# A three-phase schedule, combine weights broadcast by DMA, and attention scores taken twice

## The chip, the cores and the metric

The kernel runs on one core of one Trainium2 chip. The metric is the device time of one execution in microseconds (us). The kernel before has a median of 363.55 us over three runs (361.71 to 364.38).

## The reference

Four batches of 512 tokens, 128 wide, float32. Both layernorms have no learned scale; the FFN half is applied twice, with the same weights.

```python
    x = x + 0.5 * _L0_ffn_ref(_layernorm(x), gate_kernel, gate_bias, w_gate, w_up, w_down, sw_gate, sw_up, sw_down)
    x = x + _L0_attn_ref(_layernorm(x), Wq, Wk, Wv, Wf, bf)
    x = x + 0.5 * _L0_ffn_ref(_layernorm(x), ...)
```

The FFN routes each token to 4 of 16 experts of 64 hidden columns, but all experts are computed and weighted by a matrix `combine` that is zero where an expert was not chosen; a shared expert of 128 columns is added:

```python
        combine = jnp.einsum('nke,nk->ne', onehot, topk_weight)
        inter = jax.nn.silu(g) * u
        y_e = jnp.einsum('enm,emh->enh', inter, w_down)
        y = jnp.einsum('ne,enh->nh', combine, y_e)
```

The attention has 16 heads of 8 for the queries, one head of 8 shared for keys and values, and a band: a query sees keys at most 32 positions away. The softmax subtracts each row's maximum.

## The kernel before, in words

There are eight FFN units: four batches before the attention, four after it. A unit is 512 tokens and nine chunks of 128 hidden columns: chunks 0 to 7 hold two experts each, chunk 8 is the shared one. Tokens lie along the free axis, hidden columns on the partitions. Gate and up products are each three fp32r matmuls of 128x512 (`xt_hi`, `xt_lo` with `wg_hi`, `wg_lo`: L925 to L927). SiLU(g)*u is made of a tanh on ScalarE (L473), then `(tanh+1)*g` (`sg`, L782) and `0.5*sg*u` (`gu`, L796) on VectorE.

The combine weights of a unit are `comb`, [tokens, experts]; PE transposes them into `comb_t` and spreads two experts' rows over 64 partitions each by one matmul per chunk with a constant selector `sel` (L1038), into PSUM. In the units that run alone, ScalarE copies that to `c_sb` (L543), and GpSimd multiplies (`hid`, L384); the down projection is one fp32 matmul (L964). In units that run beside attention, VectorE multiplies from PSUM (L806), GpSimd splits the product (`hid_hi` L393, `hid_lo` L396), and the down projection is three fp32r matmuls (L959 to L961).

Units 0 and 1 run alone, units 2 to 5 run tick by tick beside the attention of batch u-2, units 6 and 7 run alone. The order of every engine is written out by small tables (`CHUNK_TICKS`, `DOWNS`, `ROUTE_ATTN`, `ROUTE_ALONE`). The routing is 23 small steps on VectorE (L625 to L684) spread over a unit. Attention goes in blocks of 64 queries: per block and head group a mask matmul (L1111) and a score matmul (L1113) with queries on the partitions, a maximum over the keys on VectorE (`neg_max`, L812), an exponential of 128x128 with that maximum as its bias on ScalarE (L492, 256 of them), 256 PE transposes (L1070), copies out of PSUM on ScalarE (`prob_t`, L484), the weighted values (L1080), and the normalisation and projection.

Two helpers recur: `wait(eng, s, ...)` waits for a semaphore count; `.then_inc(s, 1)` raises it when the instruction is done. DMAs before the change are the loads at the start and the five stores of `out`, all from SP's queue.

Of the kernel before, what the change touches and what calls it, by code (L numbers as in the profile page):

```python
# [5 lines left out]
ALU = mybir.AluOpType  # L15
# [4 lines left out]
BF16 = mybir.dt.bfloat16  # L20

P = 128
# [7 lines left out]
QB = 64  # L30
NBLK = SEQ // QB
# [3 lines left out]
LAG = 2  # L35


TICKS = NBLK + 3
CHUNK_TICKS = [0, 1, 2, 3, 5, 6, 7, 9, 10]


X_COLUMNS = {True: 4, False: 2}
LOGITS = {True: 4, False: 3}
XA_COLUMNS = {True: 8, False: 6}


Y_DONE = {True: 1, False: 0}
Y_ROWS = {True: 2, False: 1}
X_ADD = {True: 3, False: 1}
X_NORM = {True: 0, False: 0}  # L50
XA_NORM = {True: 3, False: 3}

DOWNS = {True: {3: (0,), 4: (1, 2), 5: (3,), 6: (4,), 8: (5,), 10: (6,)}, False: {e: (e - 2,) for e in range(2, CH)}}
HIDS = 5
ROUTE_STEPS = 23

ROUTE_ATTN = {5: (1, 2, 2), 6: (1, 2, 2), 7: (1, 2, 1), 8: (2, 2, 2), 9: (1, 1, 1), 10: (0, 0, 0)}
ROUTE_ALONE = {4: (1, 2, 2), 5: (1, 2, 2), 6: (1, 2, 2), 7: (1, 2, 2), 8: (1, 2, 0)}
PICKED = -1e30
ALONE = {0: 0, 1: 1, UNITS - 2: 2, UNITS - 1: 3}  # L60


def key_start(i):

    return min(max(QB * i - WINDOW, 0), SEQ - P)


def mask_kind(i):
    return 0 if i == 0 else 2 if i == NBLK - 1 else 1


def macaron(nc, x, wg, wu, wd, gk, gbias, wq, wk, wv, wf, bias_in, ones_in, ident_in, mask_in, sel_in, tri_in,
            beta_in, out):
    ctx = ExitStack()
    with ctx:
# [6 lines left out]
        def sem(name):  # L82
            return ctx.enter_context(nc.semaphore(name))


        X = sb("X", [P, UNITS, NT, D])
        wg_raw = sb("wg_raw", [P, CH * P])
        wu_raw = sb("wu_raw", [P, CH * P])
        wg_hi, wg_lo = sb("wg_hi", [P, CH * P], F32R), sb("wg_lo", [P, CH * P], F32R)
        wu_hi, wu_lo = sb("wu_hi", [P, CH * P], F32R), sb("wu_lo", [P, CH * P], F32R)  # L90
        wd_sb = sb("wd_sb", [P, CH, D])
        wd_hi, wd_lo = sb("wd_hi", [P, CH, D], F32R), sb("wd_lo", [P, CH, D], F32R)
# [3 lines left out]
        wq_raw = sb("wq_raw", [P, D])  # L96
        wq_scaled = sb("wq_scaled", [P, D])
        wk_raw = sb("wk_raw", [P, HD])
        wv_raw = sb("wv_raw", [P, HD])
        wq_hi, wq_lo = sb("wq_hi", [P, 4, P], F32R), sb("wq_lo", [P, 4, P], F32R)  # L100
        wk_hi, wk_lo = sb("wk_hi", [P, P], F32R), sb("wk_lo", [P, P], F32R)
        wv_parts = sb("wv_parts", [P, 2, HD], F32R)
        v_lo = sb("v_lo", [P, NBLK, HD])
        wf_sb = sb("wf_sb", [P, D])
# [3 lines left out]
        ident_bf = sb("ident_bf", [P, P], BF16)  # L108
        mask_raw = sb("mask_raw", [P, 3, P])
        mask = sb("mask", [P, 3, P], BF16)  # L110
        sel_raw = sb("sel_raw", [P, NP2, P])
        sel = sb("sel", [P, NP2, P], F32R)
        tri = sb("tri", [P, GROUPS, GROUPS])
        beta = sb("beta", [P, 2])
        half = sb("half", [P, NT])
        eps = sb("eps", [P, NT])
        one = sb("one", [P, 1])
        pause = sb("pause", [P, 1])
        pool_pause = sb("pool_pause", [P, NT])


        stats = sb("stats", [P, NT, 6])
        mv = sb("mv", [P, NT, 2])
        amv = sb("amv", [P, NT, 2])
        var_eps = sb("var_eps", [P, NT])
        rstd = sb("rstd", [P, NT])
        x_centred = sb("x_centred", [P, NT, D])
        xn = sb("xn", [P, NT, D])
        axn = sb("axn", [P, NT, D])
        xt_next_hi, xt_next_lo = sb("xt_next_hi", [P, SEQ], F32R), sb("xt_next_lo", [P, SEQ], F32R)  # L130
        xt_hi, xt_lo = sb("xt_hi", [P, SEQ], F32R), sb("xt_lo", [P, SEQ], F32R)
        xa_hi, xa_lo = sb("xa_hi", [P, SEQ], F32R), sb("xa_lo", [P, SEQ], F32R)
        r_exp = sb("r_exp", [P, NT, E])
        r_logit_lo = sb("r_logit_lo", [P, NT, E])
        r_logit = sb("r_logit", [P, NT, E])
        r_den = sb("r_den", [P, NT, E])
        r_score = sb("r_score", [P, NT, E])
        r_choice = sb("r_choice", [P, NT, E])
        r_pair = sb("r_pair", [P, NT * GROUPS, 6])
        r_group = sb("r_group", [P, NT, GROUPS])  # L140
        r_gt = sb("r_gt", [P, NT, GROUPS, GROUPS])
        r_eq = sb("r_eq", [P, NT, GROUPS, GROUPS])
        r_eq_tri = sb("r_eq_tri", [P, NT, GROUPS, GROUPS])
        r_before = sb("r_before", [P, NT, GROUPS, GROUPS])
# [5 lines left out]
        r_sum = sb("r_sum", [P, NT])  # L150
        r_sum_eps = sb("r_sum_eps", [P, NT])
        r_inv = sb("r_inv", [P, NT])
        r_comb = sb("r_comb", [P, NT, E])
        comb = sb("comb", [P, NT, P])
        comb_t = sb("comb_t", [P, SEQ], F32R)


        th = sb("th", [P, 2, SEQ])
        sg = sb("sg", [P, 2, SEQ])
        gu = sb("gu", [P, 2, SEQ])  # L160
        c_sb = sb("c_sb", [P, 2, SEQ])
        hid = sb("hid", [P, HIDS, SEQ])
        hid_hi, hid_lo = sb("hid_hi", [P, HIDS, SEQ], F32R), sb("hid_lo", [P, HIDS, SEQ], F32R)
# [3 lines left out]
        qk_hi = sb("qk_hi", [P, 2, SEQ], F32R)  # L167
        q_rep = sb("q_rep", [P, 2, NBLK, 2, QB], F32R)
        k_all = sb("k_all", [P, SEQ], F32R)
        k_diag = sb("k_diag", [P, 4, SEQ], F32R)  # L170
        v_one = sb("v_one", [P, NBLK, 32])
        neg_max = sb("neg_max", [P, 8])
        prob = sb("prob", [P, 2, 8, P])
        prob_t = sb("prob_t", [P, 2, 8, P])
        o_inv = sb("o_inv", [P, 8])
        o_norm = sb("o_norm", [P, 8, HD])
        o_raw = sb("o_raw", [P, 2 * P])
        o_t = sb("o_t", [P, SEQ])


        pG, pU, pA, pY = ps("pG", [P, SEQ]), ps("pU", [P, SEQ]), ps("pA", [P, SEQ]), ps("pY", [P, SEQ])
        pS0, pS1, pT, pO = ps("pS0", [P, SEQ]), ps("pS1", [P, SEQ]), ps("pT", [P, SEQ]), ps("pO", [P, SEQ])
        BACK = 2 * P
        qk_banks = [pS1, pT, pO, pS1, pS0]
        k_bank, v_bank = pS1, pT


        x_in = [sem(f"x_in{b}") for b in range(NB)]
        ident_loaded, const_in, wg_in, wu_in, wd_in, attn_w_in, route_in, out_done = (
            sem(n) for n in ("ident_loaded", "const_in", "wg_in", "wu_in", "wd_in", "attn_w_in", "route_in",  # L190
                             "out_done"))
        zeroed, consts_ready = sem("zeroed"), sem("consts_ready")
        w_hi_done, w_lo_done, w_lo_late = sem("w_hi_done"), sem("w_lo_done"), sem("w_lo_late")
        wq_scaled_done, attn_hi_done, attn_lo_done = sem("wq_scaled_done"), sem("attn_hi_done"), sem("attn_lo_done")
        bias_hi_done, bias_lo_done = sem("bias_hi_done"), sem("bias_lo_done")
        first_centred = sem("first_centred")
        stats_done, mv_done, eps_done, rstd_done, centred_done, xn_done = (
            sem(n) for n in ("stats_done", "mv_done", "eps_done", "rstd_done", "centred_done", "xn_done"))
        astats_done, amv_done, aeps_done, arstd_done, acentred_done, axn_done = (
            sem(n) for n in ("astats_done", "amv_done", "aeps_done", "arstd_done", "acentred_done", "axn_done"))  # L200
        xt_psum, xt_hi_done, xt_lo_done = sem("xt_psum"), sem("xt_hi_done"), sem("xt_lo_done")
        xa_psum, xa_hi_done, xa_lo_done = sem("xa_psum"), sem("xa_hi_done"), sem("xa_lo_done")
        logits_psum, logits_lo_done, logits_done = sem("logits_psum"), sem("logits_lo_done"), sem("logits_done")
# [1082 lines left out]
```

## Time and profile before

| | |
|---|---|
| median of the runs | 363.55 us |
| the profiled execution | 364.09 us |
| its span | 362.3 us |
| PE busy | 334.4 us, 92% |
| VectorE (DVE) busy | 278.9 us, 77% |
| ScalarE (ACT) busy | 236.3 us, 65% |
| GpSimd (POOL) busy | 172.2 us, 48% |
| DMA, share of 16 engines (hardware queue) | 4.3% |

The profiled execution stands 1.8 us above its span, which is the time around the first and last instruction, and 0.5 us above the median. Busy times are sums over instructions; PE's are modelled, since matmuls overlap. PEclk in a table of windows is the TensorE clock that was granted, as a share of full speed. A starting time in a timeline is counted from the span's start; the distance between two starts of back-to-back instructions is what one costs its engine.

### The profile page before, as it was taken

How to read it: one execution, taken by the hardware profiler on the slowest of the kernel's cores; microseconds unless marked ns; L12 is line 12 of the kernel's file. 1: busy time of each engine (PE TensorE's matmuls, PEld its weight loads, DVE VectorE, ACT ScalarE, POOL GpSimd, SP SyncE). 2: the span in 40 equal slices, each digit the busy share in tenths (PEclk: the TensorE clock that was granted, in tenths of full speed). 3: DMA queues.
4: the chain of work that ended last, by engine and by line, in shares of the span. 5: the costliest groups of instructions: out<-in, count | busy, mean ns of one | idle time of the engine just before them, and what ended most of it. 6: DMA issues, size and time to landing. Idle time of an engine off the chain costs nothing.

```text
span 362.3 us, 6327 instructions
## 1 busy us (share of the span) xinstructions
PE 334.4 (92%) x1760; PEld 225.7 (62%) x1760; DVE 278.9 (77%) x757; ACT 236.3 (65%) x626; POOL 172.2 (48%) x171
## 2 busy tenths in 40 slices
PE   6969879799999999999999999999999989996995
PEld 2657457456676568766657767557767646764762
DVE  3866977999869957878957987967986965689552
ACT  3535625345888866888875898875788874642641
POOL 4445374723862523872522863424760425743451
PEclk9869989989999999999999999999999999999999
DMA  6600000000000000000000000000010000100101
GB/s 220 203 1 0 3 0 0 2 2 0 0 2 1 3 0 2 2 2 0 4 0 0 0 0 0 0 0 2 0 31 2 2 0 2 29 1 1 32 0 29
DMA packets 6439, 5.21 MB, mean 14 GB/s; under 512 B 1162, under 2 KB 5900, under 8 KB 6412
## 3 DMA queue, kind: packets, MB, share of 16 engines
q1 hardware_dynamic: 6412, 4.89, 4.3%
q8 instruction: 12, 0.20, 0.2%
q14 instruction: 15, 0.12, 0.1%
HBM read 3.84 MB, written 1.05 MB: 13 GB/s over the span
## 4 chain that ended last, share of the span: by engine, by line
PE 71%; DVE 13%; ACT 10%; issue 5%; POOL 1%; DVEq 0%; ACTq 0%; POOLq 0%
PE pT L1070 7%; PE pY L964 5%; PE pO L1080 4%; ACT prob L492 4%; PE pA L1038 4%; PE pU L925 3%; PE pS L1113 3%; PE pS L1111 3%; PE pU L926 3%; PE pU L927 3%; PE pG L925 3%; PE pS L925 3%; PE pG L926 3%; PE pG L927 3%; PE pS L927 2%
## 5 line engine op out<-in xcount | busy, mean ns | idle before, releaser
L393 POOL TENSOR_TENSOR hid_hi<-hid,one 128x512 fp32r<-128x512 f32 x36 | 37.6, 1044 | 90.0 <-DVE hid L806 85.7
L492 ACT ACTIVATE prob<-pS,neg_max 128x128 f32<-128x128 f32 x256 | 73.2, 378 | 5.4 <-DVE neg_max L812 4.6
L384 POOL TENSOR_TENSOR hid<-gu,c_sb 128x512 f32<-128x512 f32 x32 | 41.1, 1285 | 43.4 <-ACT c_sb L543 26.0
L812 DVE TENSOR_REDUCE neg_max<-pS 128x4 f32<-128x512 f32 x64 | 43.8, 684 | 9.2 <-PE pS L1113 8.7
L473 ACT ACTIVATE th<-pG 128x512 f32<-128x512 f32 x54 | 32.6, 604 | 27.6 <-PE pG L927 26.7
L396 POOL TENSOR_TENSOR hid_lo<-hid,hid_hi 128x512 fp32r<-128x512 f32 x36 | 46.3, 1285 | 2.8
L782 DVE SCALAR_TENSOR_TENSOR sg<-th,pG 128x512 f32<-128x512 f32 x54 | 36.5, 676 | 14.2 <-ACT th L473 14.1
L484 ACT ACTIVATE prob_t<-pT 128x512 f32<-128x512 f32 x64 | 38.9, 608 | 11.8 <-PE pT L1070 11.8
L1070 PE MATMUL pT<-ident,prob 128*128 128x128 f32 x256 | 38.9, 274 | 5.4 <-ACT prob_t L484 5.4
L964 PE MATMUL pY<-hid,wd_sb 128*128 128x512 f32 x72 | 37.8, 619 | 0.4 <-POOL hid L384 0.4
L1113 PE MATMUL pS<-k_diag,q_rep 128*128 128x512 f32 x64 | 37.2, 582 | 0.0
L1070 PEld LDWEIGHTS pT<-ident,prob 128*128 128x128 f32 x256 | 29.7, 140 | 11.8 <-ACT prob L492 7.2
L796 DVE SCALAR_TENSOR_TENSOR gu<-sg,pU 128x512 f32<-128x512 f32 x48 | 32.9, 685 | 1.9 <-issue 0.9
L925 PE MATMUL pG<-xt_hi,wg_hi 128*128 128x512 f32 x54 | 28.9, 535 | 3.0 <-DVE xt_lo L723 2.8
L1111 PE MATMUL pS<-mask,ident_bf 128*128 128x512 bf16 x64 | 24.8, 387 | 0.0
L925 PE MATMUL pU<-xt_hi,wu_hi 128*128 128x512 f32 x54 | 24.3, 450 | 0.0
L1038 PE MATMUL pA<-comb_t,sel 128*128 128x512 f32 x48 | 22.7, 474 | 0.7 <-ACT comb_t L499 0.7
L806 DVE TENSOR_TENSOR hid<-gu,pA 128x512 f32<-128x512 f32 x32 | 21.9, 683 | 1.3 <-issue 0.8
L926 PE MATMUL pG<-xt_hi,wg_lo 128*128 128x512 f32 x54 | 21.8, 404 | 0.0
L926 PE MATMUL pU<-xt_hi,wu_lo 128*128 128x512 f32 x54 | 21.8, 403 | 0.0
L927 PE MATMUL pG<-xt_lo,wg_hi 128*128 128x512 f32 x54 | 21.7, 402 | 0.0
L927 PE MATMUL pU<-xt_lo,wu_hi 128*128 128x512 f32 x54 | 21.5, 399 | 0.0
(217 smaller groups left out, 785.5 us busy)
## 6 DMA issues: line engine op xcount, KB each, us to landing
X<-x SPq DMA_DIRECT2D x4, 256.0 KB, 7.8
out<-X SPq DMA_DIRECT2D x3, 256.0 KB, 2.3
wg_raw<-wg SPq DMA_DIRECT2D x1, 576.0 KB, 3.6
wu_raw<-wu SPq DMA_DIRECT2D x1, 576.0 KB, 4.8
wd_sb<-wd SPq DMA_DIRECT2D x1, 576.0 KB, 7.3
sel_raw<-sel_in SPq DMA_DIRECT2D x1, 512.0 KB, 6.2
out<-X SPq DMA_DIRECT2D x2, 128.0 KB, 1.9
mask_raw<-mask_in SPq DMA_DIRECT2D x1, 192.0 KB
```

Of the source, the lines that this page charges most:

```text
L384: pool.tensor_tensor(hid[:, e % HIDS, :], gu[:, e % 2, :], c_sb[:, e % 2, :], ALU.mult)\
L393: pool.tensor_tensor(hid_hi[:, e % HIDS, :], hid[:, e % HIDS, :], one[:].to_broadcast([P, SEQ]), ALU.mult).then_inc(hid_hi_done, 1)
L396: pool.tensor_tensor(hid_lo[:, e % HIDS, :], hid[:, e % HIDS, :], hid_hi[:, e % HIDS, :].bitcast(F32), ALU.subtract).then_inc(hid_lo_done, 1)
L484: act.activation(prob_t[:, i % 2, 4 * h:4 * h + 4, :], pT[:].rearrange("p (s k) -> p s k", s=4), ACT.Copy).then_inc(t_copied, 1)
L492: ins = act.activation(prob[:, i % 2, s, :], (pS0, pS1)[h][:, P * (s % 4):P * (s % 4 + 1)], ACT.Exp, bias=neg_max[:, s:s + 1])
L812: dve.tensor_reduce(neg_max[:, 4 * h:4 * h + 4], (pS0, pS1)[h][:].rearrange("p (s k) -> p s k", s=4), AX.X, ALU.max, negate=True).then_inc ...
L925: pe.matmul(dst, w_hi, x_hi, start=start, stop=False)
L926: pe.matmul(dst, w_lo, x_hi, start=False, stop=False)
L927: return pe.matmul(dst, w_hi, x_lo, start=False, stop=True)
L964: pe.matmul(pY[:], wd_sb[:, e, :], hid[:, e % HIDS, :], start=start, stop=stop).then_inc(down_done, 1)
L1070: ins = pe.transpose(pT[:, P * s:P * (s + 1)], prob[:, i % 2, 4 * h + s, :], ident[:])
L1113: pe.matmul(bank[:], q_rep[:, h, i, :, :].rearrange("p c q -> p (c q)"), k_diag[:, :, ks:ks + P], start=False, stop=True).then_inc(s_psum, 1)
```

## The change

It replaces nearly every engine's program. Phase FFN1 runs the 36 chunks of units 0 to 3 one after the other, phase ATTN runs 16 groups of 128 queries in slots (`t`), phase FFN2 runs the 36 chunks of units 4 to 7. `TIMELINE` is the list of slots; chunk n has its gate and up in slot n, its weighting three slots later, `hid_hi` four, `hid_lo` five and its down projection six slots later.

- The combine weights are stored from `comb_t` to DRAM, and one DMA per chunk brings two of their rows back, each repeated over 64 partitions (`c_all`, eight DMAs of 256 KB per unit, 64 in all). The selector and its matmuls and copies are gone.
- The weighting product is on GpSimd in six chunks of nine and on VectorE in two (`DVE_HID`). `hid_hi` goes to ScalarE, `hid_lo` stays on GpSimd, and the down projection is three fp32r matmuls in every chunk.
- The routing has 21 steps, in five pieces in slots 3 to 7 of a unit for the next unit; in the first unit two routings stand.
- Attention takes the scores twice. Once with queries on the partitions, in blocks of 32 queries and 96 keys, for the maximum only. This maximum is split in two parts, transposed on VectorE and put by two DMAs from GpSimd's queue as two rows under the queries (`q_t`); the second score matmuls have the keys on the partitions, and these two rows subtract the maximum. ScalarE takes the exponential in 128x512 straight into the layout that the weighted values need, so the transposes and their copies are gone. Queries and keys pass through DRAM (`q_dram`, `k_dram`) to be arranged; the masks are extra rows of the operands.
- The normalisation of x moves from GpSimd to ScalarE.

The core of the diff:

```diff
+HID_LAG, HI_LAG, LO_LAG, DOWN_LAG = 3, 4, 5, 6
+RING, HILO, CRING = 8, 3, 8
...
+        for _i, (_a, _b) in enumerate(((0, 4), (4, 8), (8, 12), (12, 16), (16, 21))):
+            ROUTE[(_kind, _s + _i)] = (_r, _a, _b)
...
+DVE_HID = (2, 6)
...
-        sel = sb("sel", [P, NP2, P], F32R)
...
+            def combine_weights(r):
+                sp.wait_ge(comb_t_done, r + 1)
+                sp.dma_start(comb_dram[r % 2], comb_t[:]).then_inc(comb_stored, 16)
+                sp.wait_ge(comb_stored, 16 * (r + 1))
+                for e in range(NP2):
+                    if r > 0:
+                        wait_hid(sp, CH * (r - 1) + e)
+                    sp.dma_start(c_all[:, e], comb_dram[r % 2, 2 * e:2 * e + 2].unsqueeze(1)
+                                 .to_broadcast([2, M, SEQ])).then_inc(c_in[e], 16)
...
+            def hid(n):
+                pool.wait_ge(gu_done, n + 1)
+                pool.wait_ge(c_in[n % CH], 16 * (n // CH + 1))
+                pool.tensor_tensor(ring[:, n % RING], ring[:, n % RING], c_all[:, n % CH], ALU.mult)\
+                    .then_inc(hid_pool, 1)
...
+            def lo(n):
+                pool.wait_ge(hi_done, n + 1)
+                pool.tensor_tensor(hid_lo[:, n % HILO], ring[:, n % RING], hid_hi[:, n % HILO].bitcast(F32),
+                                   ALU.subtract).then_inc(lo_done, 1)
...
+            def max_rows(n):
+                pool.wait_ge(m_t_done, n + 1)
+                wait(pool, st_psum, 4 * (n - 1))
+                for part in range(2):
+                    pool.dma_start(q_t[KQ - 2 + part:KQ - 1 + part, n % 2].bitcast(F32)
+                                   .rearrange("p h t -> p (h t)").rearrange("p (r q) -> p r q", q=32),
+                                   max_t[part:P:2, n % 2]).then_inc(m_in[n % 2], 16)
...
+            def spread_q(a, h):
+                pool.wait_ge(q_stage_in, 64 * (a + 1))
...
+            def exps(n, i):
+                act.wait_ge(st_psum, 4 * n + i + 1)
+                wait(act, pv_psum, n - 1)
+                act.activation(probs[:, n % 2, i], pU[:, i % 2], ACT.Exp).then_inc(exp_done, 1)
...
+            def key_scores(n, i):
+                a, g = divmod(n, G4)
+                b, heads = divmod(i, 2)
+                if i == 0:
+                    pe.wait_ge(q_t_in[n % 2], 16 * (n // 2 + 1))
+                    pe.wait_ge(k_t_in[g], 16 * (a + 1))
+                    pe.wait_ge(m_in[n % 2], 32 * (n // 2 + 1))
...
+                wait(pe, exp_done, 4 * n + i - 1)
+                pe.matmul(pU[:, i % 2], k_t[:, 2 * g + b], q_t[:, n % 2, 8 * heads:8 * heads + 8, 64 * b:64 * (b + 1)],
+                          start=True, stop=True).then_inc(st_psum, 1)
```

SP's queue at the end of its program, in the kernel before: one store of `out` after the other, each waiting for its unit.

```order
L317 DMA wf_sb<-wf 128x128
L318 DMA bias_raw<-bias_in 65x128
L319 DMA ones_raw<-ones_in 65x128
L322 DMA out<-X 128x4x128 x3
L326 DMA out<-X 128x2x128 x2
```

The same queue in the change, for units 4 to 7; the same store and eight loads stand four times in FFN1 too, where the third set has the constants of attention ahead of it:

```order
L296 DMA comb_dram<-comb_t 16x512
L301 DMA c_all<-comb_dram 128x1x512 x8
L296 DMA comb_dram<-comb_t 16x512
L301 DMA c_all<-comb_dram 128x1x512 x8
L358 DMA out<-X 128x4x128
L296 DMA comb_dram<-comb_t 16x512
L301 DMA c_all<-comb_dram 128x1x512 x8
L358 DMA out<-X 128x4x128
```

Thirty-two loads of 256 KB stand where none stood, and each set of eight has a store ahead of it whose landing SP waits for.

GpSimd in the unit alone, before: the normalisation, then eight products, and no split (`pool_pause` is a short filler).

```order
L341 TENSOR_TENSOR var_eps<-mv,eps 128x4
L343 TENSOR_TENSOR rstd<-var_eps,half 128x4
L365 TENSOR_TENSOR x_centred<-X,mv 128x512
L368 TENSOR_TENSOR xn<-x_centred,rstd 128x512
L384 TENSOR_TENSOR hid<-gu,c_sb 128x512 x8
L389 TENSOR_TENSOR pool_pause<-half 128x4
```

GpSimd in a unit of FFN2 in the change (L480 is `hid`, L485 is `hid_lo`):

```order
L459 TENSOR_TENSOR rstd<-var_eps,half 128x4
L462 TENSOR_TENSOR shift<-minus_mean,rstd 128x4
L480 TENSOR_TENSOR ring<-ring,c_all 128x512
L485 TENSOR_TENSOR hid_lo<-ring,hid_hi 128x512
L480 TENSOR_TENSOR ring<-ring,c_all 128x512
L485 TENSOR_TENSOR hid_lo<-ring,hid_hi 128x512 x2
L480 TENSOR_TENSOR ring<-ring,c_all 128x512
L485 TENSOR_TENSOR hid_lo<-ring,hid_hi 128x512 x2
```

The two 128x512 normalisation passes left GpSimd, and a split for every chunk came to it, behind the products in the same queue.

VectorE in a unit of FFN2 in the change, where a piece of the next unit's routing stands ahead of each pair of SiLU products:

```order
L734 TENSOR_TENSOR r_pair<-r_choice 128x16x3
L783 SCALAR_TENSOR_TENSOR ring<-ring,pG 128x512
L787 SCALAR_TENSOR_TENSOR ring<-ring,pU 128x512
L736 TENSOR_TENSOR r_pair<-r_choice 128x16x2
L738 TENSOR_TENSOR r_pair<-r_choice 128x16
L740 TENSOR_REDUCE r_group<-r_pair 128x16
L742 TENSOR_TENSOR r_gt<-r_group 128x64
L783 SCALAR_TENSOR_TENSOR ring<-ring,pG 128x512
L787 SCALAR_TENSOR_TENSOR ring<-ring,pU 128x512
```

Before the change the routing steps stood one or two between two of these products, over five chunks as here.

## Rows read from the trace of the kernel before

**Rows 1.** The page: engines' busy time, and the chain that ended last.

```profile
PE 334.4 (92%) x1760; PEld 225.7 (62%) x1760; DVE 278.9 (77%) x757; ACT 236.3 (65%) x626; POOL 172.2 (48%) x171
...
PE 71%; DVE 13%; ACT 10%; issue 5%; POOL 1%; DVEq 0%; ACTq 0%; POOLq 0%
```

**Rows 2.** Busy time by stretch: units 0, 1, 3, 6, 7 (length, engines, clock, DMA).

```profile
0.00:43.40 43.40, 36.04 (x114) 23.04 (x115) 30.22 (x90) 21.05 (x47) 20.40 (x29) 0.88 0.28 89
43.40:77.60 34.20, 28.97 (x105) 18.84 (x104) 29.35 (x87) 13.27 (x26) 19.50 (x18) 0.90 0.00 1
...
135.90:191.70 55.80, 54.25 (x338) 37.47 (x337) 45.02 (x125) 44.15 (x129) 27.52 (x27) 1.00 0.01 1
...
303.30:328.40 25.10, 24.80 (x110) 18.11 (x111) 18.16 (x43) 13.16 (x25) 14.23 (x13) 1.00 0.04 12
328.40:362.30 33.90, 27.09 (x99) 17.05 (x97) 19.05 (x44) 12.63 (x23) 11.92 (x11) 1.00 0.06 16
```

**Rows 3.** PE's timeline in unit 6: start, duration, instruction.

```profile
318.34 0.39 PE L926 MATMUL pS<-xt_hi,wg_lo 128*128 128x512 f32 x1
318.57 0.39 PE L927 MATMUL pS<-xt_lo,wg_hi 128*128 128x512 f32 x1
```

**Rows 4.** PE's timeline in unit 0, at the lower clock.

```profile
24.45 0.63 PE L927 MATMUL pS<-xt_lo,wu_hi 128*128 128x512 f32 x1
24.88 0.63 PE L1038 MATMUL pT<-comb_t,sel 128*128 128x512 f32 x1
```

**Rows 5.** Costliest groups: busy us, mean ns, idle before and its releaser.

```profile
L492 ACT ACTIVATE prob<-pS,neg_max 128x128 f32<-128x128 f32 x256 | 73.2, 378 | 5.4 <-DVE neg_max L812 4.6
L396 POOL TENSOR_TENSOR hid_lo<-hid,hid_hi 128x512 fp32r<-128x512 f32 x36 | 46.3, 1285 | 2.8
L812 DVE TENSOR_REDUCE neg_max<-pS 128x4 f32<-128x512 f32 x64 | 43.8, 684 | 9.2 <-PE pS L1113 8.7 <-ACT prob L492 0.2
L384 POOL TENSOR_TENSOR hid<-gu,c_sb 128x512 f32<-128x512 f32 x32 | 41.1, 1285 | 43.4 <-ACT c_sb L543 26.0 <-DVE gu L796 16.1 <-issue 1.2
```

**Rows 6.** DVE's timeline in unit 6, routing steps among the SiLU products.

```profile
322.04 0.67 DVE L782 SCALAR_TENSOR_TENSOR sg<-th,pS 128x512 f32<-128x512 f32 x1
...
322.75 0.69 DVE L796 SCALAR_TENSOR_TENSOR gu<-sg,pS 128x512 f32<-128x512 f32 x1
...
323.64 1.25 DVE L642 TENSOR_TENSOR r_gt<-r_group 128x64 f32<-128x64 f32 x1
324.81 0.21 DVE L644 TENSOR_TENSOR r_eq<-r_group 128x64 f32<-128x64 f32 x1
```

**Rows 7.** POOL's timeline in unit 0: two splits back to back.

```profile
13.49 1.01 POOL L356 TENSOR_TENSOR wg_lo<-wg_raw,wg_hi 128x384 fp32r<-128x384 f32 x1
14.46 1.00 POOL L359 TENSOR_TENSOR wu_lo<-wu_raw,wu_hi 128x384 fp32r<-128x384 f32 x1
```

**Rows 8.** DVE's timeline in the same stretch.

```profile
13.52 1.04 DVE L635 TENSOR_TENSOR r_pair<-r_choice 128x32 f32<-128x32 f32 x1
14.47 1.04 DVE L637 TENSOR_TENSOR r_pair<-r_choice 128x16 f32<-128x16 f32 x1
```

**Rows 9.** Busy by stretch: GpSimd idle, short rows loading, long rows loading, after an idle PE.

```profile
15.50:20.10 4.60, 2.10 (x5) 0.57 (x3) 4.02 (x28) 0.40 (x1) 0.00 (x0) 1.00 0.00 0
2.00:3.00 1.00, 1.00 (x2) 0.35 (x2) 0.00 (x0) 0.02 (x1) 0.00 (x0) 1.00 1.01 297
9.00:10.00 1.00, 0.78 (x8) 0.81 (x8) 1.00 (x4) 0.69 (x2) 0.00 (x0) 1.00 1.03 406
...
47.00:50.00 3.00, 2.60 (x7) 2.11 (x8) 2.93 (x13) 0.60 (x1) 1.30 (x2) 0.66 0.00 0
```

**Rows 10.** DMA issues: count, KB each, us to landing.

```profile
X<-x SPq DMA_DIRECT2D x4, 256.0 KB, 7.8
out<-X SPq DMA_DIRECT2D x3, 256.0 KB, 2.3
...
gk_raw<-gk SPq DMA_DIRECT2D x1, 8.0 KB, 1.8
```

More of the change, by code:

```diff
@@ L58 @@
-ROUTE_ALONE = {4: (1, 2, 2), 5: (1, 2, 2), 6: (1, 2, 2), 7: (1, 2, 2), 8: (1, 2, 0)}
-PICKED = -1e30
[L60 to L73, printed above, removed]
+PICKED = -1e30
+MASKED = -2.0 ** 100
+G4 = 4
+NG = NB * G4
+B32, B64 = SEQ // 32, SEQ // 64
@@ new lines, with timeline @@
+W32, W64 = 96, 128
+PAD = 32
+KROW = SEQ + 2 * PAD
+PARTS = 3 * HD
+KQ = 98
+HID_LAG, HI_LAG, LO_LAG, DOWN_LAG = 3, 4, 5, 6
+RING, HILO, CRING = 8, 3, 8
+PASS = NB * CH
+SLOTS = PASS + DOWN_LAG
+FFN1, ATTN, FFN2 = 0, 1, 2
+def timeline():
+    order = [(FFN1, s) for s in range(PASS)]
+    late = [(FFN1, s) for s in range(PASS, SLOTS)]
+    for t in range(NG + 3):
+        order.append((ATTN, t))
+        order += late[2 * t:2 * t + 2]
+    order += [(FFN2, 0), (ATTN, NG + 3)]
+    order += [(FFN2, s) for s in range(1, SLOTS)]
+    return order
@@ new lines, with on_dve, pool_hids, dve_hids @@
+Q_SPREAD = {(FFN1, 32): (0, 0), (FFN1, 34): (0, 1), (ATTN, 3): (1, 0), (ATTN, 4): (1, 1), (ATTN, 7): (2, 0),
+            (ATTN, 8): (2, 1), (ATTN, 11): (3, 0), (ATTN, 12): (3, 1)}
+PROJECT = {(ATTN, 7): 0, (ATTN, 11): 1, (ATTN, 15): 2, (ATTN, 19): 3}
+DVE_HID = (2, 6)
+def on_dve(n):
+    return n % CH in DVE_HID
+def pool_hids(n):
+    return sum(1 for m in range(n + 1) if m % CH < NP2 and not on_dve(m))
+def dve_hids(n):
+    return sum(1 for m in range(n + 1) if on_dve(m))
+FIRST_DELAY = (3, 2, 2, 1, 1)
@@ new lines, in chunks, with slot, windows, macaron @@
+def chunks(kind, s, lag):
+    if kind == ATTN:
+        return []
+    first = PASS if kind == FFN2 else 0
+    def slot(n):
+        return n - first + lag + (FIRST_DELAY[n] if lag and n < len(FIRST_DELAY) else 0)
+    return [n for n in range(first, first + PASS) if slot(n) == s]
+def windows(row, start, count, step, width):
+    return bass.AP(tensor=row.tensor, offset=row.offset + start, ap=[list(row.ap[0]), [step, count], [1, width]])
+def macaron(nc, x, wg, wu, wd, gk, gbias, wq, wkv, wf, bias_in, ones_in, ident_in, tri_in, mask32_in, qrows_in,
+            krows_in, out):
@@ new lines, in _ @@
+            pool.wait_ge(w_hi_done, 7)
+            pool.tensor_tensor(third(wd_lo, 0), third(wd_raw, 0), third(wd_hi, 0).bitcast(F32), ALU.subtract)\
+                .then_inc(w_lo_pool, 1)
+            for slot in TIMELINE:
+                kind, t = slot
+                if slot in X_STATS:
+                    rstd_of(X_STATS[slot])
+                for n in chunks(kind, t, HID_LAG):
+                    if n % CH < NP2 and not on_dve(n):
+                        hid(n)
+                for n in chunks(kind, t, LO_LAG):
+                    lo(n)
+                if slot in XA_NORM:
+                    normalize_attention(XA_NORM[slot])
+                if kind == ATTN and 1 <= t <= NG:
+                    max_rows(t - 1)
+                if slot in Q_SPREAD:
+                    spread_q(*Q_SPREAD[slot])
@@ L686, in route @@
-                ins.then_inc(route_step, 1)
-            def route_part(run, attn, t, m):
-                parts = [(tick, n, count) for tick, counts in (ROUTE_ATTN if attn else ROUTE_ALONE).items()
-                         for n, count in enumerate(counts)]
-                done = sum(count for tick, n, count in parts if (tick, n) < (t, m))
-                here = sum(count for tick, n, count in parts if (tick, n) == (t, m))
-                for k in range(done + 1, done + here + 1):
-                    route(run, k)
```

1684 lines of the change are left out of this document (815 added, 869 removed).

## The prediction

> **What bounds the kernel now.** I read the page first. PE is busy 92% of the span and makes 71% of the chain of waits [rows 1], so PE sets the time on the whole. The table by stretch shows where: a unit that runs beside attention takes 55.8 us with PE busy 54.25 at full clock; unit 6, alone, 25.1 us with 24.80 [rows 2]. Units 0 and 1 (43.4 and 34.2 us) are not PE's: there the clock is 0.88 and 0.90 and the routing on DVE is in the way. So the kernel is four PE-bound stretches of about 56 us, 25 to 34 us for each unit alone, and a start. DMA does next to nothing after the start (share 0.00 to 0.06) [rows 2].
>
> **What a chunk costs PE.** Back-to-back 128x512 matmuls start 0.23 us apart [rows 3], at the lower clock 0.43 us [rows 4]. A chunk of the change has nine, so 9 x 0.233 = 2.1 us, a unit 18.9 us and some 1.5 us of transposes and logits: about 20.5 us. The selector matmul goes, and so do 256 probability transposes. PE alone would therefore give well under the present time. The question is who is late next.
>
> **The loads of the weights.** New are 64 loads of 256 KB (c_all). Chunk n's weighting waits for its load; its hi, lo and down follow in order on ACT, GpSimd and PE, so a late load stops every queue some chunks later: the ring (8 buffers) and PE's order (down n-6 stands ahead of gate n+1) leave no more room than that. Hence only the rate of the loads counts, against 2.1 to 3.4 us per chunk elsewhere. No load of the trace has this form. Those that are there have 128 rows outermost and use all 16 engines: 297 GB/s with rows of 512 B, 406 GB/s with rows of 4.6 KB, both at DMA share 1.0 [rows 9]. The new source is written as two rows, each repeated 64 times: its outermost count is 2. The two ends:
> - All 16 engines share a load: 256 KB at 406 GB/s, 0.65 us. Hidden everywhere.
> - The work is divided by the outermost count, so two engines carry it, 128 KB each. One engine is 406/16 = 25.4 GB/s with long rows, 5.2 us; 297/16 = 18.6 GB/s with short ones, 7.1 us. Rows here are 2 KB: 512 B take 27.5 ns, 4608 B 181 ns, on the line between them 2048 B take 85 ns, and 64 of them 5.4 us. I take 5.5 us.
>
> I choose the second end, with 60%: all transfers of before that use 16 engines have a count outermost that 16 divides, this one has not, and nothing else in its description could divide it. The Trainium skill ("DMA: Bandwidth & Descriptors", "Why a DMA increments its semaphore by 16 and not by 1") says that a transfer runs on the largest number of engines up to 16 that divides the slowest dimension of both sides, which is 2 here, and that these are the lowest-numbered, so that two such loads do not run beside each other. No row here shows it. With that page's figure of 27 GiB/s per engine a load would take 4.5 us by estimate, and the sum below would be 462 us.
>
> **The sum with 5.5 us loads.** In us from the start:
> - First load begins at 29. Before, the second weight matmul stands at 24.9 [rows 4], behind the same routing; a store and a load's own latency, 1.8 us each by the small load [rows 10], come to it.
> - 32 loads of FFN1: 176.
> - SP waits for each later store to land, and the store stands behind the loads in flight: 3 x (1.8 + 1.8) = 11. Ahead of the third set SP also issues some 14 DMAs of constants and waits for them: 12. Together: 228.
> - Attention's q_stage loads are issued behind the last set, so GpSimd's spread_q, which stands ahead of the last products in its queue, holds 4 products and 8 splits, 12 x 1.285 [rows 5], and two copies of about 2: 19. At 247 the attention is free.
> - Attention: 16 slots. Per slot ACT has four exponentials and two copies, 3.2 us by 0.6 for a 128x512; DVE two maxima of 1.5 x 684 ns [rows 5] and about 1 us of small steps, 3.1; PE about 2.7 (four scores of 384 columns, four of 512, eight values of 256, at 0.233 per 512, and five transposes). Scores wait for the maximum and exponentials for scores in buffer pairs, so I take 4.2: 67. Per batch the q, k, v chain and the projection add 6, less 4 once: 20; ramp (four slots deep) 14; the routing of unit 4, 3. In all 104, of which 12 lie under the late part of FFN1: 92. At 339 it is done.
> - FFN2's stream starts with comb 4, ten before that, at 329: + 176 + 11 = 516.
> - Last product, split, down, shared chunk, copy, transposes, add and store (2.3 [rows 10]): 8. 524; with 1.8 around the span, as in the profiled execution before (364.09, half a microsecond over the median), **526**.
>
> In this case the port, clock and order of GpSimd cost nothing: they lie under 5.5 us per chunk. The bounds: loads of 5.2 give 507, and without the gaps for stores 485; loads of 6.5 give 590, of 7.1 628. Its own range is 480 to 600.
>
> **The sum with hidden loads.** GpSimd: 6 products and 9 splits, 15 x 1.285 = 19.3 us [rows 5], normalisation 1.6: just over PE's. ACT: tanh and hi, 18 x 0.6, and 5 copies: 14. DVE: nine pairs at 1.32 (starts 322.04, 322.75, next at 323.36) [rows 6] 11.9, two products 1.4, statistics, columns, logits and add 2.9, routing 6.7 (17 of its steps took 4.6 with GpSimd idle [rows 9]): 22.9. To this come waits: a step with two operands from SBUF took 1.25 us against 0.21 for its twin [rows 6], about what a GpSimd product takes, and with GpSimd's operations back to back each of two such steps took one of them, 1.04 us [rows 7, 8]. Eleven steps could wait, at most 11.4 us; none, at least 0. In the change GpSimd is busy 90% of a unit, so its queue is seldom empty, and a piece of routing stands ahead of the pair that PE's buffers wait for. I take 6.5, and 0.6 for hid. A routed unit: 30 to 31 us, against 25.1 for unit 6 before. Sum: start 11.5, unit 0 (two routings, lower clock) 38, units 1 to 3 31 + 34 + 24 (the middle one with attention's weights, the last unrouted), attention 104, three routed units 93, the last 21.5, tail 8.5: 365.5, with 1.8 **367**.
>
> What the change takes away is then spent again: four stretches of 55.8 (223) held four units and the attention; now four units are about 115 (three routed, one not) and attention 104. Nothing runs beside anything.
>
> **The rivals.**
> 1. *Loads hidden, port waits as costed*: 367 us, 335 to 390. For it: the queues in rows 6 to 8. Against it: only if the loads spread. 22%; of this 4 faster, 6 the same, 12 slower.
> 2. *Loads hidden, port waits hidden too* (the other side). The point is 2.6 us per chunk: if DVE stays under it, units go at PE's and GpSimd's rate. With 2.5 us of waits per unit instead of 6.5, seven routings give 28 less, 339 us. For it: where GpSimd waits for ACT's hi, DVE's steps pass, as 0.21 in rows 6. 12%, faster.
> 3. *Loads hidden, PE loses its clock.* After an idle stretch the clock was 0.66 [rows 9], and in routed units PE would be busy two thirds. At 0.43 per matmul a chunk takes 3.9 us, a unit 35 in place of 30.5: seven units and slower scores give 400 to 410. 6%, slower. The same value covers a slot of attention at 6 us, should the way of the maximum through GpSimd's DMAs not fit in its two slots.
> 4. The forecast: 60%, slower.
>
> Faster by over 1%: 0.16. Within 1% (3.6 us, what a measurement of this kernel can tell from no change): 0.06. Slower: 0.60 + 0.12 + 0.06 = 0.78. The range: 350 to 580 leaves out rival 2 and a little of rival 1 below, and the dearest loads above, in all about 0.2. The time is the likeliest case's, **526**.
>
> **What would show it.** By steps: c_all's DMA line with 5 to 6 us to landing or far more where it queues; DMA share near 2/16 = 0.12 throughout both FFN phases, at some 50 GB/s; GpSimd's products waiting for DMA c_all; chunks in FFN 5.5 us apart, with PE busy under 45% and a clock at times at its lower level; attention's stretch about 90 us. Wrong if c_all lands in 2 to 3 us and the FFN chunks come 2.1 to 3.4 us apart: then DVE's steps with 1.2 us, or their absence, tell rival 1 from 2. If the loads take 5.5 but the time is under 480, the loads overlapped each other, or the spread_q term was too large.

## The result and the profile after

The change takes 582.1 us (median; 580.3 to 585.2), the kernel before 364.7 beside it. The ratio is 1.600, 95% interval 1.594 to 1.606. The forecast was 526 us with a range of 350 to 580: the direction and what the loads cost hold, but the time lies 56 us above the forecast and 2 us outside the range. Two of the variants below (eight rows outermost, and attention without its maximum) ran twice each, 426.1 and 416.0 us and 395.2 and 388.5 us, the first of each pair at a lower granted clock; the faster one is compared, and the trace is of the slower one.

The page of the changed kernel: engines, two of the lines in 40 slices, the DMA queue and the chain that ended last ([rows 1] has the first and the last for the kernel before).

```profile
PE 339.2 (58%) x1476; PEld 234.3 (40%) x1476; DVE 245.5 (42%) x673; ACT 175.2 (30%) x345; POOL 210.5 (36%) x224
...
PEclk9975557786857975656888989779867769767856
DMA  5001200112411341161626362101111111111110
...
q1 hardware_dynamic: 42410, 36.44, 21.4%
...
DMA 41%; PE 16%; SPq 14%; issue 10%; DVE 9%; POOL 5%; ACT 3%; DVEq 0%; ACTq 0%; POOLq 0%
```

PE went from 71% of the chain to 16%, and DMA has 41%, with 14% in SP's queue behind it. In the whole second half of the FFN work (the right end of the DMA line) the engines of DMA are busy one tenth, and yet they are what everything waits for. The groups of the change, with the idle time before them, name the transfer; the last field is what ended the idle time ([rows 5] has the old product, L384, which waited for ScalarE):

```profile
L480 POOL TENSOR_TENSOR ring<-ring,c_all 128x512 f32<-128x512 f32 x48 | 61.0, 1272 | 221.4 <-DMA c_all<-comb_dram 216.7
L936 PE MATMUL pY<-hid_hi,wd_hi 128*128 128x512 f32 x72 | 44.1, 613 | 145.7 <-POOL hid_lo L485 144.8
...
L793 DVE TENSOR_TENSOR ring<-ring,c_all 128x512 f32<-128x512 f32 x16 | 13.3, 832 | 52.4 <-DMA c_all<-comb_dram 52.4
```

POOL's timeline in FFN2 (start, duration, instruction, idle time before it and who ended it):

```profile
504.88 1.27 POOL L480 TENSOR_TENSOR ring<-ring,c_all 128x512 f32<-128x512 f32 x1 [6.53 <-DMA c_all<-comb_dram]
506.10 1.27 POOL L485 TENSOR_TENSOR hid_lo<-ring,hid_hi 128x512 fp32r<-128x512 f32 x1
510.01 1.27 POOL L480 TENSOR_TENSOR ring<-ring,c_all 128x512 f32<-128x512 f32 x1 [2.64 <-DMA c_all<-comb_dram]
511.24 1.26 POOL L485 TENSOR_TENSOR hid_lo<-ring,hid_hi 128x512 fp32r<-128x512 f32 x1
515.12 1.28 POOL L480 TENSOR_TENSOR ring<-ring,c_all 128x512 f32<-128x512 f32 x1 [2.62 <-DMA c_all<-comb_dram]
```

The products stand 5.13 and 5.11 us apart: that is what one load takes. Two engines of 25.4 GB/s, as in the long rows of the start [rows 9], would take 5.2. One of the prediction's signs did not appear: it expected PE busy under 45% in the FFN, and from 401 to 570 us PE is busy 112.85 of 169 us, 67%, because the granted clock is 0.74 there. At the lower clock's 0.43 us per matmul [rows 4], nine of them are already 3.9 of 5.1 us.

### The profile page after: what moved, and what is told of

Its sections match the earlier page's. It is cut to its first block, busy times and chain, and to the rows that moved or that the text cites. A ratio compares the mean times of both kernels' runs of the same rounds, so it can differ in the third digit from the quotient of the medians.

```text
span 582.6 us, 5172 instructions
## 1 busy us (share of the span) xinstructions
PE 339.2 (58%) x1476; PEld 234.3 (40%) x1476; DVE 245.5 (42%) x673; ACT 175.2 (30%) x345; POOL 210.5 (36%) x224
## 4 chain that ended last, share of the span: by engine, by line
DMA 41%; PE 16%; SPq 14%; issue 10%; DVE 9%; POOL 5%; ACT 3%; DVEq 0%; ACTq 0%; POOLq 0%
DMA c_all<-comb_dram 28%; DMA comb_dram<-comb_t 7%; SPq L301 6%; DMA X<-x 3%; PE pY L1104 3%; PE pU L1091 2%; POOL ring L480 2%; SPq L358 2%; SPq L393 2%; PE p L1146 2%; POOL hid_lo L485 1%; DMA q_t<-max_t 1%; DVE ring L783 1%; PE pG L1076 1%; DMA mask_dram<-mask_in 1%
## 5 line engine op out<-in xcount | busy, mean ns | idle before, releaser
L480 POOL TENSOR_TENSOR ring<-ring,c_all 128x512 f32<-128x512 f32 x48 | 61.0, 1272 | 221.4 <-DMA c_all<-comb_dram 216.7
L936 PE MATMUL pY<-hid_hi,wd_hi 128*128 128x512 f32 x72 | 44.1, 613 | 145.7 <-POOL hid_lo L485 144.8
L783 DVE SCALAR_TENSOR_TENSOR ring<-ring,pG 128x512 f32<-128x512 f32 x72 | 49.2, 683 | 149.0 <-ACT ring L566 149.0
L485 POOL TENSOR_TENSOR hid_lo<-ring,hid_hi 128x512 fp32r<-128x512 f32 x72 | 91.3, 1279 | 8.1 <-ACT hid_hi L574 7.9
L566 ACT ACTIVATE ring<-pG 128x512 f32<-128x512 f32 x72 | 42.8, 594 | 160.5 <-PE pG L938 122.4
L574 ACT ACTIVATE hid_hi<-ring 128x512 fp32r<-128x512 f32 x72 | 45.1, 628 | 139.9 <-POOL ring L480 120.8
L787 DVE SCALAR_TENSOR_TENSOR ring<-ring,pU 128x512 f32<-128x512 f32 x72 | 49.4, 686 | 2.9 <-DVE ring L783 0.4
L610 ACT ACTIVATE probs<-pU 128x512 f32<-128x512 f32 x64 | 34.7, 594 | 23.9 <-PE pU L1091 23.6
L937 PE MATMUL pY<-hid_hi,wd_lo 128*128 128x512 f32 x72 | 37.8, 525 | 0.0
L938 PE MATMUL pY<-hid_lo,wd_hi 128*128 128x512 f32 x72 | 37.5, 521 | 0.0
L1091 PE MATMUL pU<-q_t,k_t 98*128 98x512 f32 x64 | 26.3, 485 | 2.5 <-DMA q_t<-max_t 2.1
```

The costliest lines, as they stand in the source:

```text
L480: pool.tensor_tensor(ring[:, n % RING], ring[:, n % RING], c_all[:, n % CH], ALU.mult)\
L485: pool.tensor_tensor(hid_lo[:, n % HILO], ring[:, n % RING], hid_hi[:, n % HILO].bitcast(F32), ALU.subtract).then_inc(lo_done, 1)
L566: act.activation(ring[:, n % RING], pG[:, n % 2], ACT.Tanh, scale=0.5).then_inc(tanh_done, 1)
L574: act.activation(hid_hi[:, n % HILO], ring[:, n % RING], ACT.Copy).then_inc(hi_done, 1)
L610: act.activation(probs[:, n % 2, i], pU[:, i % 2], ACT.Exp).then_inc(exp_done, 1)
L783: dve.scalar_tensor_tensor(ring[:, n % RING], ring[:, n % RING], 1.0, pG[:, n % 2], ALU.add, ALU.mult)\
```

## The experiments

The kernel before took 363.7 to 364.0 us beside all of them.

**The same loads with 64 outermost.** The theory to test: the outermost count sets how many engines share a load. The rival: reading two DRAM rows over and over is slow in itself. The experts of a chunk are interleaved over the partitions, by a permutation of the weights; bytes and row length are the same.

```diff
-                    sp.dma_start(c_all[:, e], comb_dram[r % 2, 2 * e:2 * e + 2].unsqueeze(1)
-                                 .to_broadcast([2, M, SEQ])).then_inc(c_in[e], 16)
+                    sp.dma_start(c_all[:, e], comb_dram[r % 2, 2 * e:2 * e + 2].unsqueeze(0)
+                                 .to_broadcast([M, 2, SEQ])).then_inc(c_in[e], 16)
```

Expected: 

> The change with the two experts of a chunk interleaved over the partitions (weights permuted to match), so that each load's source has the 64 repeats outermost and the two rows second; bytes, rows of 2 KB and number of loads are the same. Theory A (the outermost count sets how many engines share a load: 2 before, 16 now): a load lands in 1 to 3 us instead of 5.1 us after the other, GpSimd's idle time before the products falls from 217 us to under 40, the time is 340 to 410, my value 385 (367 of the prediction's rival 1 plus what attention took longer than costed, about 20). Theory B (reading the same two DRAM rows over and over is slow on any number of engines): 560 to 585.

Measured: 407.9 us (405.1 to 410.9), 174 less than the change by this order of two dimensions alone. It is 23 above theory A's own value and just inside its range. GpSimd's products and the loads, in this kernel:

```profile
L480 POOL TENSOR_TENSOR ring<-ring,c_all 128x512 f32<-128x512 f32 x48 | 61.5, 1284 | 50.9 <-DVE ring L787 32.8 <-DMA c_all<-comb_dram 18.1
```

```profile
c_all<-comb_dram SPq DMA_DIRECT2D x64, 256.0 KB, 4.2
```

The wait for the loads went from 216.7 us to 18.1. The whole idle time before the products is 50.9, where under 40 was expected, and a load lands 4.2 us after its issue, where 1 to 3 were: eight are issued in 5 us, so each lands behind others.

**Four and eight rows outermost.** The store writes each weight row two or four times, and the load's source has 4 or 8 rows outermost.

```diff
-                sp.dma_start(comb_dram[r % 2], comb_t[:]).then_inc(comb_stored, 16)
+                sp.dma_start(comb_dram[r % 2], comb_t[:].unsqueeze(1).to_broadcast([E, 2, SEQ]))\
+                    .then_inc(comb_stored, 16)
...
+                    sp.dma_start(c_all[:, e], comb_dram[r % 2, 2 * e:2 * e + 2].rearrange("e q t -> (e q) t")
+                                 .unsqueeze(1).to_broadcast([4, 32, SEQ])).then_inc(c_in[e], 16)
```

Expected of four: 

> The change with each weight row stored twice in DRAM, so that a load's source has 4 rows outermost, each repeated 32 times. Theory A: 4 engines, 64 KB each, 2.6 us per load where the loads stand one behind the other, DMA share about 0.25 there; the chunks at 2.5 to 3.4 us mostly cover it: 385 to 420. Theory B: the number of different rows hardly matters, 5 us per load, 560 to 585.

Expected of eight: 

> The same with each row stored four times, 8 rows outermost, each repeated 16 times. Theory A: 8 engines, 1.3 us per load, within 10 us of the kernel with 64 outermost. Theory B: 560 to 585.

Measured: 455.6 us with four and 416.0 with eight, the second 8 above the kernel with 64 outermost. Busy time by stretch while loads stream, with the DMA share and GB/s at the end of each row: the change, then four, eight and 64 outermost.

```profile
440.00:470.00 30.00, 21.45 (x68) 15.99 (x69) 17.24 (x53) 9.55 (x19) 13.87 (x14) 0.78 0.13 50
```

```profile
79.00:89.00 10.00, 9.65 (x34) 7.10 (x34) 7.53 (x15) 4.35 (x9) 5.78 (x5) 0.83 0.25 96
```

```profile
72.00:78.00 6.00, 6.00 (x21) 4.70 (x21) 3.90 (x7) 2.72 (x7) 3.47 (x3) 0.74 0.49 181
```

```profile
62.00:66.00 4.00, 4.00 (x13) 3.25 (x14) 1.17 (x3) 1.12 (x4) 2.46 (x2) 0.62 0.88 282
```

The shares are those of 2, 4, 8 and nearly all of 16 engines, and the rate about doubles with each of the first two steps; the last stretch has a share of 0.88, short of 1. The rule of the Trainium skill that the prediction named ("DMA: Bandwidth & Descriptors") is borne out by these four rows in the number of engines (which ones they are, no row shows), and the rival has fallen. The time with four, 456, is 36 above the top of what was expected of it, though a load of 2.7 us is shorter than a chunk: GpSimd still waited 72.6 us for loads. The starts of the weights' stores in SP's queue show where the time goes, in us from one store to the next; the last column is the kernel with 64 outermost:

| stretch | four | 64 |
|---|---|---|
| first to second store | 43.0 | 27.0 |
| second to third | 39.8 | 29.1 |
| third to fourth | 35.8 | 35.4 |
| fourth to fifth, over the attention | 165.7 | 148.0 |
| fifth to eighth, per unit | 34.2, 33.6, 33.6 | 34.2, 32.5, 33.3 |

In the units of FFN2, where little else stands in SP's queue, four engines are nearly as good as sixteen. The rest is lost where x, the constants and attention's operands stand in the queue behind the loads, as the next two experiments show for the change. That these are all of it was not tried.

**The loads of x first.** In the change, SP issues x for batches 2 and 3 behind the first eight weight loads:

```diff
-            combine_weights(0)
             for b in (2, 3):
                 sp.dma_start(X[:, b], x_t[b]).then_inc(x_in[b], 16)
+            combine_weights(0)
             combine_weights(1)
```

Expected: 

> The change with the loads of x for batches 2 and 3 issued ahead of the first weight loads instead of behind them; the weight loads keep their two rows outermost. In the profile VectorE waits 26 us for that load in slot 7, with the end of the next unit's routing behind it, and the second unit's weight loads begin at 95.6 where the first's ended at about 75. If that wait sets the gap, the second set begins about 17 us earlier and the time is 560 to 568; if the gap is set by what PE does before the transpose of the weights, the time stays within 5 us of 582.

Measured: 566.2 us (565.2 to 568.7), 16 less. DVE's timeline in the change, and SP's, show what it was:

```profile
78.46 0.87 DVE L692 BATCH_NORM_STATS2 stats<-X 128x6 f32<-128x128 f32 x4 [25.93 <-DMA X<-x]
```

```profile
33.86 28.14 SPq L301 DMA_DIRECT2D c_all<-comb_dram  x8
62.05 9.64 SPq L362 DMA_DIRECT2D X<-x  x2
93.60 0.33 SPq L296 DMA_DIRECT2D comb_dram<-comb_t  x1
95.59 29.91 SPq L301 DMA_DIRECT2D c_all<-comb_dram  x8
```

The load of x was issued at 62.1 us and landed at 78.4, behind the eight that two engines still carried (the last of these is due at 77.5 by 5.12 us each). SP's issue is held as well: 28 us for eight issues, 5.1 with 64 outermost. VectorE waited 26 us for it, with the end of the next routing behind that wait. In the experiment the second set begins at 78.0 in place of 95.6.

**The constants first too.**

Expected: 

> The change, 2 rows outermost, with x for batches 2 and 3 ahead of the first weight loads (566 us by itself) and attention's constants ahead of the second set instead of behind it. In the profile of the change 21 us lie between the last landing of the second set and the first of the third, with 14 constant transfers and two waits in SP's queue there. If they make that gap, 10 to 17 us go, 549 to 557; if the weights of the third unit are not ready earlier, under 4.

The edit moves attention's constant transfers from behind `combine_weights(1)` ahead of it. Measured: 566.2 us, no gain over the same time with x alone first. The second set then begins at 96.3 instead of 78.0, and the third at 139.8 instead of 140.6: the gap was moved, not closed. So those transfers cost some 18 us in either place; that is shown, but which of them takes it was not tried.

**GpSimd's short steps later.** With 64 outermost the next wait stood at the head of GpSimd's queue. Its timeline there:

```profile
290.38 1.28 POOL L485 TENSOR_TENSOR hid_lo<-ring,hid_hi 128x512 fp32r<-128x512 f32 x1
301.07 0.20 POOL L455 TENSOR_TENSOR var_eps<-mv,eps 128x4 f32<-128x4 f32 x1 [9.41 <-DVE mv L696]
301.22 0.20 POOL L457 TENSOR_TENSOR minus_mean<-mv,minus 128x4 f32<-128x4 f32 x1
301.37 1.03 POOL L459 TENSOR_TENSOR rstd<-var_eps,half 128x4 f32<-128x4 f32 x1
302.48 0.20 POOL L462 TENSOR_TENSOR shift<-minus_mean,rstd 128x4 f32<-128x4 f32 x1
302.64 1.26 POOL L480 TENSOR_TENSOR ring<-ring,c_all 128x512 f32<-128x512 f32 x1
```

```diff
-                if slot in X_STATS:
-                    rstd_of(X_STATS[slot])
                 for n in chunks(kind, t, HID_LAG):
...
                     lo(n)
+                if (kind, t - 1) in X_STATS:
+                    rstd_of(X_STATS[(kind, t - 1)])
```

Expected: 

> The kernel with 64 outermost, and on GpSimd the short normalisation steps (var_eps to shift) moved behind the products and splits of their slot and one slot later; nothing else. In the profile with 64 outermost GpSimd stands idle 55.7 us before var_eps, waiting for VectorE's statistics, with products behind it that were ready (9.4 us in one unit of FFN2). Theory A (this wait at the head of GpSimd's queue is what the split, the down projection and PE then wait for): 20 to 40 us go, 368 to 388. Theory B (VectorE with routing between the SiLU products sets the unit anyway): under 8 us go, 400 or more.

Expected with x first as well: 

> Both: 64 outermost, the normalisation steps later on GpSimd, and the loads of x for batches 2 and 3 ahead of the first weight loads. With fast loads x waits only 5 us behind them instead of 41, so of the 16 us that the same move gave with 2 outermost little is left: 2 to 8 us under the kernel with the later steps alone. If that move's gain came from something else than the load's place in the queue, it is 12 or more again.

Measured: 393.1 us (391.9 to 394.2) and 390.0 (389.1 to 393.6). The first is 15 us less, between the two theories: the wait was real, and part of it is what set the unit. The second is 3 less again, where 2 to 8 were expected; single executions of the two overlap, so this 3 is not clear of the spread.

**No loads after the first unit.**

Expected: 

> The last kernel with the weight loads of the first unit only; the seven later units multiply by those stale weights, so their loads and their traffic are left out (the stores stay). If the loads at 16 engines are hidden, the time stays within 4 us of the kernel that loads; if they still cost by their latency after each store or by traffic, it is 10 or more lower.

Measured: 391.3 us, against 390.0 with all loads. With 16 engines per load the loads cost nothing that shows.

**Routing once.**

Expected: 

> The kernel with 64 outermost, later normalisation steps and x first, with the 21 routing steps left out in all units but the first; the others weight by the first unit's weights. Theory A (VectorE, with routing steps between the SiLU products, sets a routed unit of about 32 us): units fall to GpSimd's and PE's 21 to 25 us, seven of them give 45 to 75 us, 315 to 345. Theory B (PE's order and GpSimd's chain set the unit): under 20 us, 370 or more.

Measured: 349.4 us. That is 41 less, where 45 to 75 were expected, and the time is 4 above the range given. The routing on VectorE is a large part of what sets the routed units, but not as much as theory A had it: without routing the stores of the weights in FFN2 stand 26.3, 26.2 and 22.2 us apart, with it 33.3, 32.7 and 29.5. PE's granted clock rose with it, from 0.85, 0.93 and 0.96 in these units to 0.94, 1.00 and 1.00, so some of the gain may be PE's, and how much was not separated.

**Routing with one operand in PSUM.** The steps of units 5 to 7 keep their order; `b_eq` and others lie in the bank `p0`:

```diff
+                b_eq = bank(r_eq, 64, (NT, GROUPS, GROUPS))
+                b_eq_tri = bank(r_eq_tri, 128, (NT, GROUPS, GROUPS))
...
-                    ins = dve.tensor_tensor(r_eq[:], other, own, ALU.is_equal)
+                    ins = dve.tensor_tensor(b_eq, other, own, ALU.is_equal)
...
-                    ins = dve.tensor_tensor(r_eq_tri[:], r_eq[:],
+                    ins = dve.tensor_tensor(b_eq_tri, b_eq,
```

Expected: 

> The same kernel (with all routing), but in units 5 to 7's routing the operands of nine of the eleven two-operand steps are arranged so that one is read from PSUM (a bank that is free then); two short steps more. Theory A (steps with both operands in SBUF wait for a GpSimd operation to end, 1.2 us in place of 0.2): those steps take 0.2 us beside a busy GpSimd, and three units become 4 to 6 us shorter: 372 to 379. Theory B (the steps are long for another reason, or the unit is not VectorE's): 387 to 393.

Measured: 380.1 us (375.1 to 380.7), 10 less for three units, where 11 to 18 less were expected. The three units became 3.3, 2.4 and 4.0 us shorter (their stores stand 30.0, 30.3 and 25.5 us apart). DVE's timeline, first of the kernel with both operands in SBUF, then of this one:

```profile
307.79 0.61 DVE L744 TENSOR_TENSOR r_eq<-r_group 128x64 f32<-128x64 f32 x1
308.44 1.22 DVE L746 TENSOR_TENSOR r_eq_tri<-r_eq,tri 128x64 f32<-128x64 f32 x1
309.69 1.22 DVE L749 TENSOR_TENSOR r_before<-r_gt,r_eq_tri 128x64 f32<-128x64 f32 x1
```

```profile
305.22 0.23 DVE L772 TENSOR_TENSOR p<-p,r_group 128x64 f32<-128x64 f32 x1
305.48 0.23 DVE L774 TENSOR_TENSOR p<-p,tri 128x64 f32<-128x64 f32 x1
305.75 0.22 DVE L777 TENSOR_TENSOR r_before<-r_gt,p 128x64 f32<-128x64 f32 x1
```

The same three steps take 3.1 us with SBUF operands and 0.7 with one from PSUM. GpSimd runs products and splits of 1.3 us without a pause beside both. So it is the place of the operands, and not the step, that decides whether the step is stretched to about what a GpSimd operation takes.

**Attention without its maximum.**

Expected: 

> The kernel with 64 outermost, later normalisation steps and x first, with attention's first scores, their maximum on VectorE, its rows by GpSimd's DMAs and the arrangement of operands for them left out: the exponential is taken of the plain scores. Slots of attention took about 5.3 us where 4.2 were costed. If the second taking of the scores is what fills them, they fall to about 4 us and 18 to 35 us go, 355 to 372; if values, transposes and projection on PE fill them, under 10 us go.

Measured: 388.5 us, against 390.0 (389.1 to 393.6): no gain that is clear of the spread. But it does not decide between its two theories. Busy by stretch in attention, with the maximum and then without; the value third from the end is the clock:

```profile
160.00:190.00 30.00, 23.81 (x157) 13.90 (x157) 16.44 (x44) 16.24 (x33) 9.81 (x15) 0.89 0.43 107
```

```profile
160.00:190.00 30.00, 23.05 (x130) 12.48 (x134) 5.45 (x20) 14.69 (x30) 3.19 (x4) 0.61 0.20 58
```

VectorE's work there fell to a third and PE got fewer instructions, but PE's clock was 0.61 in place of 0.89, and the fewer instructions took as long. From 134 to 262 us it is 0.76 against 0.89. Over its whole span the execution of 388.5 us had 0.885, and the kernel with the maximum 0.90 to 0.93, so its clock is lower too, but by less. What the maximum costs at an equal clock stays open, and so does why the clock fell.

## Where the prediction failed, and what of it held

**The step that failed.** Two terms of the sum were mis-sized: the gaps in SP's queue between the sets of loads (23 us costed, 53 measured), with the loads of x at nothing, and the attention behind them (111 costed, 147 measured). The range held both at these values, and they alone are 66 us. What held is the choice of the mechanism and its price: two engines share a load, one load at a time. The load was costed at 5.5 us and took 5.12; that gave back 21 us, so the total was as near as it was partly because errors cancelled.

**The sum.** It was 524 for the span and the span is 582.6. Where a product waits for its load it gives the landing; between them, 5.12 us per load. In us:

| term | costed | measured | difference |
|---|---|---|---|
| first load landed | 29 + 5.5 = 34.5 | 41.6 | +7 |
| 31 further loads of FFN1 | 170 | 159 | -11 |
| gaps between its four sets | 23 | 21 + 21 + 11 = 53 | +30 |
| last landing to the end of attention | 19 + 92 = 111 | 254 to 401 = 147 | +36 |
| FFN2's first load issued, against that end | 10 before | 8 before | +2 |
| FFN2's loads and gaps | 187 | 393 to 570 = 177 | -10 |
| tail | 8 | 12 | +4 |

- *The first load.* It was issued at 33.9 where 29 was costed, and landed 7.8 us later instead of 5.5.
- *The gaps.* I followed SP's queue for the stores and the constants, and not for x: its load stands behind the first set, and 16 us were that, as the experiment shows. The constants I costed at 12; they cost 18. The third gap, 11 where 3.6 was costed, is SP's queue too: ScalarE had the weights ready at 189.1, but q_rep's and k_diag's constants (behind loads in flight, in the lines below) and the stores of q and k stood ahead of their store:

```profile
188.51 0.59 ACT L561 ACTIVATE comb_t<-p 16x512 f32<-16x512 f32 x1 [0.57 <-PE p L974]
```

```profile
187.91 4.97 SPq L387 DMA_DIRECT2D q_rep<-eye_dram  x1
192.92 8.73 SPq L393 DMA_DIRECT2D k_diag<-mask_dram  x1
...
207.17 0.31 SPq L296 DMA_DIRECT2D comb_dram<-comb_t  x1
```

- *Attention.* Of the 36, 10 lie ahead of it: the q_stage loads landed at 264, not at 254 with the last weights. GpSimd's held products and splits then took the 18 us that were costed at 19. The shortest slot goes round in 4.3 us (319.36 less 315.08 below), about the 4.2 that was costed for each. Short were the part per batch and the ramp. The additions of the projection to X (L858) start at 322.73, 350.55, 377.47 and 400.3, so the second and third batch took 27.8 and 26.9 us where four slots and 6 us are 22.8; the last, which has no next batch to prepare, took 22.8. In the first, 22 us passed from its first scores (272.1) to its first weighted values (294.4), where the ramp was costed at 14, and 29 from those to its end. So three batches are 15 us too short and the ramp 8, which is 23 of the 26 left. The chain of waits in the second batch (start, duration, what):

```profile
315.08 1.04 PE pY L1104 x16
316.15 0.61 ACT o_raw L615
316.80 0.66 PE pY L1115 x4
318.50 0.85 PE pU L1091 x2
319.36 1.00 PE pY L1104 x16
320.79 1.92 PE p L1146 x32
322.73 0.70 DVE X L858
323.57 0.64 PE p L1041 x4
324.23 0.61 ACT xa_hi L593
...
327.59 1.04 PE pY L1104 x16
...
347.18 1.00 PE pY L1104 x16
```

The projection, the addition to x, the transposes of the next batch and their copy all use one PSUM bank (`p0` in the kernel) and stand one behind the other, and PE's slots stand behind them: from 319.36 to 327.59 are 8.2 us for one slot. That a second bank would take this away is likely from the order, and was not tried. With 64 outermost the second and third batch took the same, 27.9 and 26.8 us, so it is not the loads' doing.

**The range.** Its upper end took a dearer load as the one unknown and left the untried terms (attention, queue order) at their single values; they were short by 66 us, and the loads were 21 too dear. The bounds should have come from the terms that no row showed, of which attention was the largest. The likeliest case had a range of its own, 480 to 600, which holds 582; the stated one, 350 to 580, cut it at the top.

**The rivals.** Rival 1 (loads hidden) had 367 us; measured with 64 outermost: 408. Attention's batches are as slow in it as in the change, and the routed units of FFN2 are 34.2, 32.5 and 33.3 us apart where 31 was costed. GpSimd's wait for the statistics, which the experiments put at 15, was not costed. Its port waits were right in kind: 1.2 us steps beside a busy GpSimd, 0.2 without. Rival 2 (port waits hidden too, 339) would need them gone and attention as costed: with the waits gone in three units it is 380. Rival 3 (PE loses its clock, 400 to 410) has the number 408, but hardly its mechanism: the clock in those three units was 0.96, 0.87 and 0.91, and moving GpSimd's short steps alone took 15 us away. In the change the low clock of the FFN stretches, 0.61 to 0.85, comes while PE waits for loads; that it costs nothing there is argued from the products that wait for a DMA, and was not tried.

**What would have saved it.** No version here that does the whole work beats the kernel before; the best took 380 us, ratio 1.040 (1.031 to 1.049). Only the one that leaves out seven of eight routings is faster, 349.4 us, ratio 0.960 (0.954 to 0.966). The attention, from the q_stage loads' landing to its end, takes 137 us with only the last chunks of FFN1, the routing for unit 4 and the first chunks of FFN2 beside it, where before it shared 223 us with four units.

## What to carry to other kernels

Look at the outermost count of both sides of every transfer before its bytes: two rows repeated over 64 partitions went at 50 GB/s, the same bytes with the repeats outermost at 282. When loads on two engines were in flight here, what was issued behind them in that queue landed behind them, so follow each such transfer to who waits for it. And a range must widen by the terms that no row shows, not by the best-known one.

## What the runs showed of the hardware that was not expected

- With the first scores and their maximum left out, PE's clock in a stretch of attention was 0.61 in place of 0.89, and the time did not fall.
- SP needed 28 to 30 us to issue eight loads on two engines, 12 on four, and 5 to 6.5 on eight or sixteen: on two and four engines, the issues take as long as moving most of the loads does.
- A routing step with one operand in PSUM and one in SBUF ran in 0.22 us beside a GpSimd that is busy without a pause, and the same step with both in SBUF took up to 1.3.
